# Graph attention on one core: the side matmuls of a slot ahead of its transposes

## The chip, the cores and the metric

The kernel runs on one core of a Trainium2 chip. Its time is the device time of one execution in microseconds (us); of several executions the median counts. Five engines work from programs of their own and meet at semaphores: TensorE (PE in the profile, PEld for its weight loads), VectorE (DVE), ScalarE (ACT), GpSimd (POOL) and SyncE (SP), which here issues the DMAs.

## The reference

Eight graphs of 1024 nodes with 512 features each go through one attention layer with 16 heads of 32 columns. The adjacency matrix is added to the scores twice.

```python
h = jnp.maximum(_layernorm(x, axis=-1), 0.0)
q = split_heads(h @ Wq.T); k = split_heads(h @ Wk.T); v = split_heads(h @ Wv.T)
a = jnp.einsum('bhnd,bhmd->bhnm', q, k) * D ** (-0.5) + (adj + adj)[:, None]
row_nonzero = jnp.any(a != 0, axis=-1, keepdims=True)
a = jnp.where(row_nonzero, a, -jnp.inf)
p = jax.nn.softmax(a, axis=-1)                 # NaN becomes 0
o = jnp.einsum('bhnm,bhmd->bhnd', p, v)
return x + o.transpose(0, 2, 1, 3).reshape(B, N, D) @ Wo.T
```

## The kernel before

A unit is one head of one tile of 128 rows of one graph: 1024 scores per row. A graph has 128 units, the program 1024. The units run through slots, one slot per unit number u, and each engine's program is written out by hand, slot by slot.

For unit u, PE makes the scores (`scores`, L617: two matmuls of 512 columns, into PSUM banks 0 to 3 in turn). VectorE adds the adjacency and takes the row's maximum in one pass (L816). ScalarE takes the exponential and its sum (L747). PE transposes the 128x1024 probabilities in eight steps into banks 4 and 5 (`turn_probs`, L627); ScalarE copies the first four to SBUF (L756), VectorE the last four (L826). Before the first and the fifth transpose PE waits until the copy of the unit before has emptied the bank. After eight units, in a product slot (u divisible by 8), 64 small matmuls multiply the probabilities by V (`times_v`, L642). Two slots later the reciprocal sums are transposed too (`turn_rec`, L652), for the normalisation on VectorE (L891) in the fourth.

PE works ahead: in slot u it makes the scores of unit u+2. A product slot makes two units' scores, and the slot behind it none.

Everything else that PE has to do is cut into side pieces, 384 of them, each spread over a fixed range of slots (`PIECES`): projections k and q (twelve matmuls of 512 columns, mostly three a slot, L671), sums z of the scores (L687, one slot), projections v (24 of 256 columns, L680), transposes ln of the normalised input (L692, one slot) and the output projection out (L704). All pieces use one PSUM bank, number 7. So the first matmul of a piece waits until the piece before has been evacuated:

```python
if part == 0 and n:
    pe.wait_ge(s_evac, n)
```

ScalarE evacuates k, q, v and ln (L773, L775, L765, L777), VectorE z and out (L877, L881, L884). Both do it at the beginning of the slot after the piece's last one, which in their programs is behind their copy of that last slot's transposes. For ScalarE:

```python
for u in range(UNITS + TAIL):
    for n, kind, g, i in finished_at(u - 1):
        evacuate(n, kind, g, i)
    ...
    for w in units_of([u]):
        copy_turned(w)
```

The order on PE in a slot is: scores, transposes of the unit, a second unit's scores and the product by V in a product slot, transposes of the reciprocals, the part of the side piece.

Of the kernel before, what the change touches and what calls it, by code (L numbers as in the profile page):

```python
# [117 lines left out]
def splits_before(n):  # L118

    return sum(kind in SPLIT for _, kind, _, _ in PIECES[:n])  # L120
# [6 lines left out]
def parts_at(slot):  # L127
    return [(n, p[0].index(slot), len(p[0]), *p[1:]) for n, p in enumerate(PIECES) if slot in p[0]]
# [6 lines left out]
def beside_product(u):  # L135

    return u > 0 and u % PAIR == 0


def units_of(units):  # L140

    return [u for u in units if u < UNITS]


def scores_in(u):

    if beside_product(u):
        ahead = [u + LEAD], [u + LEAD + 1]
    else:
        ahead = [] if beside_product(u - 1) else [u + LEAD], []  # L150
    return [units_of(units) for units in ahead]


def product_at(slot, u):

    n = (u - slot) // PAIR - 1
    return [n] if (u - slot) % PAIR == 0 and 0 <= n < PRODUCTS_ALL else []


def unit(u):  # L160

    g, s = divmod(u, UPG)
    return g, s // HPG, s % HPG
# [5 lines left out]
def adj_attention_block(nc, x, adj, wq, wk, wv, wo, y):  # L169
    with ExitStack() as ctx:  # L170
# [104 lines left out]
        def _(sp):  # L275
# [159 lines left out]
            for u in range(UNITS + TAIL + 1):  # L435
# [31 lines left out]
                for _, part, _, kind, x_of, i in parts_at(u + 4):  # L467
                    if kind == "out" and part == 0 and x_of + 1 < B:
                        load_heads(x_of, i)
                for _, part, _, kind, x_of, i in parts_at(u + 1):  # L470
                    if kind == "out" and part == 0 and x_of + 1 < B:
                        load_residual(x_of, i)
# [132 lines left out]
        def _(pe):  # L605
            def scores(u):

                g, t, h = unit(u)
                if u >= 2:
                    pe.wait_ge(s_max, u - 1)  # L610
                if u % UPG == 0:
                    pe.wait_ge(s_kst, 16 * ROWS4 * (g + 1))
                    pe.wait_ge(s_qst[0], 16 * ROWS4 * (g + 1))
                if u % UPG == UPG // 2:
                    pe.wait_ge(s_qst[1], 16 * ROWS4 * (g + 1))
                for half in range(2):
                    mm = pe.matmul(ps[:, 2 * (u % 2) + half, :], q_stack[:, h, t * P:(t + 1) * P],  # L617
                                   k_stack[:, g % 2, h, half * HALF:(half + 1) * HALF], start=True, stop=True)
                mm.then_inc(s_qk, 1)

            def turn_probs(u):
                pe.wait_ge(s_exp, u + 1)
                for half in range(2):
                    if u:
                        pe.wait_ge(s_copy[half], u)
                    for c in range(4):
                        mm = pe.transpose(ps[:, 4 + half, c * P:(c + 1) * P],  # L627
                                          prob[:, u % DEEP, (4 * half + c) * P:(4 * half + c + 1) * P], ident[:])
                    mm.then_inc(s_turn, 1)

            def times_v(n):

                g = n // 4
                if n:
                    pe.wait_ge(s_norm, n)
                pe.wait_ge(s_copy[0], PAIR * (n + 1))
                pe.wait_ge(s_copy[1], PAIR * (n + 1))
                if n % (NP // VH) == 0:
                    pe.wait_ge(s_evac, NUMBER["v", n // (NP // VH), NT // TPV - 1] + 1)
                for c in range(MC):  # L640
                    for h in range(HPG):
                        mm = pe.matmul(ps[h * HD:(h + 1) * HD, 6, 0:2 * P],  # L642
                                       v_sb[:, g // 2 % VH, c, (g % 2) * P + h * HD:(g % 2) * P + (h + 1) * HD],
                                       probT[:, h, c, :], start=(c == 0), stop=(c == MC - 1))
                    if c == MC // 2 - 1:
                        mm.then_inc(s_pv1, 1)
                mm.then_inc(s_pv, 1)

            def turn_rec(n):
                pe.wait_ge(s_rec, n + 1)  # L650
                for j in range(2):
                    mm = pe.transpose(rec_out[:, j * P:(j + 1) * P],  # L652
                                      rec_rep[:, j * HPG:(j + 1) * HPG].rearrange("p h d -> p (h d)"), ident[:])
                mm.then_inc(s_rt, 1)

            def piece(n, part, parts, kind, g, i):

                if part == 0 and n:
                    pe.wait_ge(s_evac, n)
                steps = [(c, p) for c in range(DC) for p in PRODUCTS]  # L660
                here = range(part * len(steps) // parts, (part + 1) * len(steps) // parts)
                if kind in QK_WEIGHTS:

                    which = QK_WEIGHTS.index(kind)
                    if i == 0 and part == 0:
                        pe.wait_ge(s_wp[which], 16 * (g + 1))
                    if g % G == 0 and kind == "k" and part == 0:
                        pe.wait_ge(s_lo, splits_before(NUMBER["ln", g // G, (i + 1) * NT // 2 - 1] + 1))
                    for k in here:
                        c, (pw, ph) = steps[k]  # L670
                        mm = pe.matmul(side_bank, w_proj[:, which, pw, c, :], hT[ph][:, c, i * HALF:(i + 1) * HALF],  # L671
                                       start=(k == 0), stop=(k == len(steps) - 1))
                elif kind == "v":

                    if i == 0 and part == 0:
                        pe.wait_ge(s_wv, 16 * (g + 1))
                    for k in range(part * TPV * len(steps) // parts, (part + 1) * TPV * len(steps) // parts):
                        j, (c, (pw, ph)) = k // len(steps), steps[k % len(steps)]
                        rows = slice((TPV * i + j) * P, (TPV * i + j + 1) * P)
                        mm = pe.matmul(side_bank[:, j * VW:(j + 1) * VW], hT[ph][:, c, rows], w_v[:, pw, c, :],  # L680
                                       start=(k % len(steps) == 0), stop=(k % len(steps) == len(steps) - 1))
                elif kind == "z":

                    q_raw = raw[:, splits_before(NUMBER["q", g, i]) % RAWS, :]
                    pe.wait_ge(s_kheads, g + 1)
                    for j in range(NT // 2):
                        mm = pe.matmul(side_bank[:, j * HPG:(j + 1) * HPG], q_raw[:, j * P:(j + 1) * P],  # L687
                                       k_heads[:, g % 2, :], start=True, stop=True)
                elif kind == "ln":
                    pe.wait_ge(s_xn, g * NT + i + 1)  # L690
                    for c in range(DC):
                        mm = pe.transpose(side_bank[:, c * P:(c + 1) * P], x_ln[:, i % 2, c * P:(c + 1) * P], ident[:])  # L692
                else:

                    rows = slice(i * P, (i + 1) * P)
                    if part == 0 and g + 1 < B:
                        pe.wait_ge(s_oin[i % 2], 32 * (g * (NT // 2) + i // 2 + 1))
                    elif part == 0:
                        pe.wait_ge(s_oend, 32)
                        pe.wait_ge(s_olo, g * NP + (G - 1) * 4 + i // 2 + 1)  # L700
                    for k in here:
                        c, (pw, po) = steps[k]
                        heads = o_in[:, i % 2, po, c, :] if g + 1 < B else hT[po][:, c, rows]
                        mm = pe.matmul(side_bank, heads, w_out[:, pw, c, :],  # L704
                                       start=(k == 0), stop=(k == len(steps) - 1))
                if part == parts - 1:
                    mm.then_inc(s_piece, 1)
# [17 lines left out]
            for u in range(UNITS + TAIL):  # L725
                ahead, further = scores_in(u)
                for w in ahead:
                    scores(w)
                for w in units_of([u]):
                    turn_probs(w)  # L730
                for w in further:
                    scores(w)
                for n in product_at(0, u):
                    times_v(n)
                for n in product_at(2, u):
                    turn_rec(n)
                for n, part, parts, kind, g, i in parts_at(u):
                    piece(n, part, parts, kind, g, i)


        @block.scalar
# [214 lines left out]
```

## Time and profile before

| what | us |
|---|---|
| median of 3 runs | 2825.66 |
| lowest and highest | 2823.49, 2826.49 |
| the profiled execution | 2824.34 |
| its span, first to last instruction | 2822.6 |
| PE busy | 2737.6 (97%) |
| VectorE busy | 2147.9 (76%) |
| ScalarE busy | 1966.2 (70%) |
| GpSimd busy | 745.5 (26%) |

The busy times say how full an engine is, and PE's are modelled, since matmuls are pipelined. The chain of waits is followed back from the last instruction and names what each moment hung on. The timeline gives the start and length of single instructions; where an instruction waited, the idle time before it and what ended it stand behind it in brackets. PE runs every float32 matmul of small tiles in more than one step, so the sums z are four matmuls in the program and eight in the trace.

### The profile page before, as it was taken

How to read it: one execution, taken by the hardware profiler on the slowest of the kernel's cores; microseconds unless marked ns; L12 is line 12 of the kernel's file. 1: busy time of each engine (PE TensorE's matmuls, PEld its weight loads, DVE VectorE, ACT ScalarE, POOL GpSimd, SP SyncE). 2: the span in 40 equal slices, each digit the busy share in tenths (PEclk: the TensorE clock that was granted, in tenths of full speed). 3: DMA queues.
4: the chain of work that ended last, by engine and by line, in shares of the span. 5: the costliest groups of instructions: out<-in, count | busy, mean ns of one | idle time of the engine just before them, and what ended most of it. 6: DMA issues, size and time to landing. Idle time of an engine off the chain costs nothing.

```text
span 2822.6 us, 60517 instructions
## 1 busy us (share of the span) xinstructions
PE 2737.6 (97%) x23360; PEld 2213.6 (78%) x23360; DVE 2147.9 (76%) x4165; ACT 1966.2 (70%) x3537; POOL 745.5 (26%) x1078
## 2 busy tenths in 40 slices
PE   4799999999999999999999999999999999999998
PEld 3588688887888778788788888888788887888776
DVE  2487877778778777877778777778877878777785
ACT  2476877677777777777777677777777777777674
POOL 3231314122241222413223132322214122231100
PEclk7899999999999999999999999999999999999999
DMA  7576655677566856768557685577855687565762
GB/s 260 142 214 197 163 161 166 197 222 206 163 185 194 236 169 173 207 182 241 162 166 204 201 238 156 159 212 207 231 164 161 193 230 200 164 191 151 199 182 68
DMA packets 280476, 530.34 MB, mean 188 GB/s; under 512 B 21632, under 2 KB 119936, under 8 KB 278144
## 3 DMA queue, kind: packets, MB, share of 16 engines
q1 hardware_dynamic: 280192, 526.47, 65.6%
q8 instruction: 188, 3.08, 0.5%
q14 instruction: 96, 0.79, 0.1%
HBM read 404.75 MB, written 121.63 MB: 186 GB/s over the span
## 4 chain that ended last, share of the span: by engine, by line
PE 88%; DVE 8%; DMA 2%; issue 1%; ACT 1%; POOL 0%; SPq 0%; POOLq 0%; DVEq 0%
PE ps L627 28%; PE ps L642 16%; PE ps L617 15%; PE ps L671 12%; PE ps L680 7%; PE ps L704 6%; DVE prob L816 4%; DVE probT L826 2%; PE ps L687 2%; DMA x_ln<-in_x 1%; PE ps L652 1%; PE ps L692 1%; DVE o_norm L891 1%; DMA q_split<-qf 0%; DVE x_res L881 0%
## 5 line engine op out<-in xcount | busy, mean ns | idle before, releaser
L816 DVE CUSTOM_DVE_ANT_0 prob<-ps,adj_sb 128x1024 f32<-128x1024 f32 x1024 | 1249.0, 1221 | 282.9 <-PE ps L617 272.6
L747 ACT ACTIVATE prob<-prob,neg_max 128x1024 f32<-128x1024 f32 x1024 | 1181.0, 1153 | 201.5 <-DVE neg_max L816 200.1
L627 PE MATMUL ps<-ident,prob 128*128 128x128 f32 x8192 | 1082.5, 274 | 16.1 <-DVE probT L826 8.8
L627 PEld LDWEIGHTS ps<-ident,prob 128*128 128x128 f32 x8192 | 945.6, 140 | 184.9 <-issue 33.5
L826 DVE COPY probT<-ps 128x512 f32<-128x512 f32 x1024 | 702.8, 686 | 302.2 <-PE ps L642 181.3
L756 ACT COPY probT<-ps 128x512 f32<-128x512 f32 x1024 | 598.4, 584 | 373.8 <-PE ps L627 278.1
L617 PE MATMUL ps<-k_stack,q_stack 128*128 128x512 f32 x2048 | 662.2, 404 | 19.1 <-DMA q_stack<-q_split 18.6
L642 PE MATMUL ps<-probT,v_sb 128*32 128x256 f32 x8192 | 468.6, 381 | 0.0
L671 PE MATMUL ps<-hT_hi,w_proj 128*128 128x512 f32 x1024 | 443.4, 437 | 2.5 <-ACT raw L773 1.6
L617 PEld LDWEIGHTS ps<-k_stack,q_stack 128*128 128x128 f32 x2048 | 357.2, 189 | 75.1 <-issue 18.6
L642 PEld LDWEIGHTS ps<-probT,v_sb 128*32 128x32 f32 x8192 | 253.1, 110 | 200.3 <-issue 46.5
L569 POOL CAST o_hl<-o_norm 128x256 fp32r<-128x256 f32 x120 | 47.7, 398 | 926.5 <-DVE o_norm L891 926.5
L671 PEld LDWEIGHTS ps<-hT_hi,w_proj 128*128 128x128 f32 x1024 | 193.9, 189 | 45.3 <-issue 18.9
L680 PE MATMUL ps<-w_v,hT_hi 128*128 128x256 f32 x1024 | 211.4, 294 | 0.0
L671 PE MATMUL ps<-hT_lo,w_proj 128*128 128x512 f32 x512 | 201.4, 393 | 0.0
L704 PE MATMUL ps<-w_out,o_in 128*128 128x512 f32 x672 | 196.6, 414 | 0.0
L747 ACT ACTIVATION_READ_ACCUMULATOR prob<-prob,neg_max 128x1 f32 x1024 | 194.1, 190 | 0.0
L680 PEld LDWEIGHTS ps<-w_v,hT_hi 128*128 128x128 f32 x1024 | 163.4, 191 | 6.8 <-issue 6.2
L680 PE MATMUL ps<-w_v,hT_lo 128*128 128x256 f32 x512 | 150.0, 293 | 0.0
L704 PEld LDWEIGHTS ps<-w_out,o_in 128*128 128x128 f32 x672 | 113.7, 189 | 13.9
L546 POOL CAST kf<-raw 128x512 fp32r<-128x512 f32 x64 | 39.1, 610 | 294.3 <-ACT raw L773 291.1
L546 POOL CAST hT_hi<-raw 128x512 fp32r<-128x512 f32 x64 | 39.1, 612 | 265.1 <-ACT raw L777 265.1
(70 smaller groups left out, 1821.7 us busy)
## 6 DMA issues: line engine op xcount, KB each, us to landing
adj_sb<-in_adj SPq DMA_DIRECT2D x256, 512.0 KB, 4.4
k_stack<-k_split SPq DMA_DIRECT2D x128, 512.0 KB, 8.1
q_stack<-q_split SPq DMA_DIRECT2D x256, 256.0 KB, 5.6
x_ln<-in_x SPq DMA_DIRECT2D x132, 256.0 KB, 4.3
w_proj<-w_split SPq DMA_DIRECT2D x64, 512.0 KB, 4.0
k_split<-kf SPq DMA_DIRECT2D x64, 512.0 KB, 3.9
q_split<-qf SPq DMA_DIRECT2D x64, 512.0 KB, 5.8
o_split<-o_hl SPq DMA_DIRECT2D x120, 256.0 KB, 6.3
```

The costliest lines, as they stand in the source:

```text
L546: pool.tensor_copy(hi, whole).then_inc(s_hi, 1)
L617: mm = pe.matmul(ps[:, 2 * (u % 2) + half, :], q_stack[:, h, t * P:(t + 1) * P], k_stack[:, g % 2, h, half * HALF:(half + 1) * HALF], star ...
L627: mm = pe.transpose(ps[:, 4 + half, c * P:(c + 1) * P], prob[:, u % DEEP, (4 * half + c) * P:(4 * half + c + 1) * P], ident[:])
L642: mm = pe.matmul(ps[h * HD:(h + 1) * HD, 6, 0:2 * P], v_sb[:, g // 2 % VH, c, (g % 2) * P + h * HD:(g % 2) * P + (h + 1) * HD], probT[:, h ...
L671: mm = pe.matmul(side_bank, w_proj[:, which, pw, c, :], hT[ph][:, c, i * HALF:(i + 1) * HALF], start=(k == 0), stop=(k == len(steps) - 1))
L680: mm = pe.matmul(side_bank[:, j * VW:(j + 1) * VW], hT[ph][:, c, rows], w_v[:, pw, c, :], start=(k % len(steps) == 0), stop=(k % len(steps ...
L687: mm = pe.matmul(side_bank[:, j * HPG:(j + 1) * HPG], q_raw[:, j * P:(j + 1) * P], k_heads[:, g % 2, :], start=True, stop=True)
L704: mm = pe.matmul(side_bank, heads, w_out[:, pw, c, :], start=(k == 0), stop=(k == len(steps) - 1))
L747: act.activation(prob[:, u % DEEP, :], prob[:, u % DEEP, :], ACT.Exp, bias=neg_max[:, n % 2, u % PAIR:u % PAIR + 1], scale=-1.0, accum_out ...
L756: act.copy(probT[:, h, 0:4, (t % 2) * P:(t % 2 + 1) * P], ps[:, 4, :].rearrange("p (c n) -> p c n", n=P)).then_inc(s_copy[0], 1)
L816: dve.tensor_tensor_reduce(prob[:, u % DEEP, :], ps[:, 2 * (u % 2):2 * (u % 2) + 2, :].rearrange("p h m -> p (h m)"), adj_sb[:, tile % 2, ...
L826: dve.tensor_copy(probT[:, h, 4:8, (t % 2) * P:(t % 2 + 1) * P], ps[:, 5, :].rearrange("p (c n) -> p c n", n=P)).then_inc(s_copy[1], 1)
```

## The change

In slots that are not product slots, PE does the part of the side piece ahead of the unit's transposes: scores, transposes of the reciprocals where there are any, side part, transposes. In product slots the side part stays at the end. The transposes of the reciprocals move up with it; they fall in the second slot behind a product slot only. The programs of the other engines are not touched, nor are waits, buffers or the table of pieces.

```diff
                 ahead, further = scores_in(u)
                 for w in ahead:
                     scores(w)
+                for n in product_at(2, u):
+                    turn_rec(n)
+                if not beside_product(u):
+                    for n, part, parts, kind, g, i in parts_at(u):
+                        piece(n, part, parts, kind, g, i)
                 for w in units_of([u]):
                     turn_probs(w)
                 for w in further:
                     scores(w)
                 for n in product_at(0, u):
                     times_v(n)
-                for n in product_at(2, u):
-                    turn_rec(n)
-                for n, part, parts, kind, g, i in parts_at(u):
-                    piece(n, part, parts, kind, g, i)
+                if beside_product(u):
+                    for n, part, parts, kind, g, i in parts_at(u):
+                        piece(n, part, parts, kind, g, i)
```

`beside_product(u)` is true where u is a positive multiple of eight.

The first place is on PE in the first graph, in regular slots around the end of a q piece, a z piece of one slot, and the start of the next q piece. L617 are scores, L627 transposes, L671 parts of q, L687 is z. Before:

```order
L617 MATMUL ps<-k_stack,q_stack 128x512 x2
L627 MATMUL ps<-ident,prob 128x128 x8
L671 MATMUL ps<-hT_hi,w_proj 128x512
L671 MATMUL ps<-hT_lo,w_proj 128x512
L671 MATMUL ps<-hT_hi,w_proj 128x512
L617 MATMUL ps<-k_stack,q_stack 128x512 x2
L627 MATMUL ps<-ident,prob 128x128 x8
L687 MATMUL ps<-k_heads,raw 128x4 x4
L617 MATMUL ps<-k_stack,q_stack 128x512 x2
L627 MATMUL ps<-ident,prob 128x128 x8
```

And the same three slots now:

```order
L617 MATMUL ps<-k_stack,q_stack 128x512 x2
L671 MATMUL ps<-hT_hi,w_proj 128x512
L671 MATMUL ps<-hT_lo,w_proj 128x512
L671 MATMUL ps<-hT_hi,w_proj 128x512
L627 MATMUL ps<-ident,prob 128x128 x8
L617 MATMUL ps<-k_stack,q_stack 128x512 x2
L687 MATMUL ps<-k_heads,raw 128x4 x4
L627 MATMUL ps<-ident,prob 128x128 x8
```

Between the last matmul of a piece and the first of the next stood scores and transposes, in this order; now it is transposes and scores.

The second place is on PE at a product slot that ends with a part of a q piece, and the slot behind it; L642 is the product by V. Before:

```order
L627 MATMUL ps<-ident,prob 128x128 x8
L617 MATMUL ps<-k_stack,q_stack 128x512 x2
L642 MATMUL ps<-probT,v_sb 32x256 x32
L671 MATMUL ps<-hT_hi,w_proj 128x512
L671 MATMUL ps<-hT_lo,w_proj 128x512
L671 MATMUL ps<-hT_hi,w_proj 128x512
L627 MATMUL ps<-ident,prob 128x128 x8
L671 MATMUL ps<-hT_hi,w_proj 128x512
L671 MATMUL ps<-hT_lo,w_proj 128x512
L671 MATMUL ps<-hT_hi,w_proj 128x512
```

And now:

```order
L627 MATMUL ps<-ident,prob 128x128 x8
L617 MATMUL ps<-k_stack,q_stack 128x512 x2
L642 MATMUL ps<-probT,v_sb 32x256 x32
L671 MATMUL ps<-hT_hi,w_proj 128x512
L671 MATMUL ps<-hT_lo,w_proj 128x512
L671 MATMUL ps<-hT_hi,w_proj 128x512 x2
L671 MATMUL ps<-hT_lo,w_proj 128x512
L671 MATMUL ps<-hT_hi,w_proj 128x512
L627 MATMUL ps<-ident,prob 128x128 x8
```

The parts of the two slots stand back to back, with no transposes between them.

On ScalarE nothing moved. Around the end of a q piece its program reads, before and now: exponentials (L747), copy of the transposes (L756), evacuation of the piece (L777 is that of ln, L775 of q), the next exponentials:

```order
L747 ACTIVATE prob,row_sum<-prob,neg_max 128x1024
L756 COPY probT<-ps 128x4x128
L775 ACTIVATE raw<-ps 128x512
L747 ACTIVATE prob,row_sum<-prob,neg_max 128x1024
```

The evacuation stands behind the copy of the transposes of the slot in which the piece ended.

## Rows read from the trace of the kernel before

**Rows 1.** The page: busy time per engine, and the granted clock in 40 slices.

```profile
PE 2737.6 (97%) x23360; PEld 2213.6 (78%) x23360; DVE 2147.9 (76%) x4165; ACT 1966.2 (70%) x3537; POOL 745.5 (26%) x1078
...
PEclk7899999999999999999999999999999999999999
```

**Rows 2.** The chain of waits: start us, us, what; a q part, reciprocals' transposes.

```profile
1400.43 0.70 PE ps L671 x3
...
1414.52 0.22 PE ps L652 x2
```

**Rows 3.** The timeline of a regular slot: start us, us, engine, line, operation.

```profile
1402.99 0.63 PE L617 MATMUL ps<-k_stack,q_stack 128*128 128x512 f32 x2
...
1403.46 1.04 PE L627 MATMUL ps<-ident,prob 128*128 128x128 f32 x8
1403.66 1.22 DVE L816 CUSTOM_DVE_ANT_0 prob<-ps,adj_sb 128x1024 f32<-128x1024 f32 x1 [0.20 <-PE ps L617]
...
1404.09 0.59 ACT L756 COPY probT<-ps 128x512 f32<-128x512 f32 x1
...
1404.25 0.47 PE L671 MATMUL ps<-hT_hi,w_proj 128*128 128x512 f32 x1
...
1404.81 0.69 DVE L826 COPY probT<-ps 128x512 f32<-128x512 f32 x1
1405.02 0.63 PE L617 MATMUL ps<-k_stack,q_stack 128*128 128x512 f32 x2
1405.22 0.60 ACT L775 ACTIVATE raw<-ps 128x512 f32<-128x512 f32 x1 [0.54 <-PE ps L671]
```

**Rows 4.** The timeline behind a product slot: transposes, VectorE's copy that waits for them.

```profile
1411.42 1.07 PE L627 MATMUL ps<-ident,prob 128*128 128x128 f32 x8
...
1412.53 0.69 DVE L826 COPY probT<-ps 128x512 f32<-128x512 f32 x1 [0.76 <-PE ps L627]
```

**Rows 5.** The timeline where both copying engines are late: each copy, its engine's next operation.

```profile
1398.64 0.58 ACT L756 COPY probT<-ps 128x512 f32<-128x512 f32 x1
...
1398.88 0.68 DVE L826 COPY probT<-ps 128x512 f32<-128x512 f32 x1
1399.11 1.16 ACT L747 ACTIVATE prob<-prob,neg_max 128x1024 f32<-128x1024 f32 x1
...
1399.47 1.22 DVE L816 CUSTOM_DVE_ANT_0 prob<-ps,adj_sb 128x1024 f32<-128x1024 f32 x1
```

**Rows 6.** The timeline at the start, where pieces stand back to back.

```profile
67.55 0.60 ACT L773 ACTIVATE raw<-ps 128x512 f32<-128x512 f32 x1 [3.09 <-PE ps L671]
68.04 0.19 ACT L773 ACTIVATION_READ_ACCUMULATOR raw<-ps 128x1 f32 x1
...
70.95 0.39 PE L671 MATMUL ps<-hT_hi,w_proj 128*128 128x512 f32 x1
71.38 0.60 ACT L775 ACTIVATE raw<-ps 128x512 f32<-128x512 f32 x1 [3.15 <-PE ps L671]
...
72.03 1.05 PE L687 MATMUL ps<-k_heads,raw 128*128 128x4 f32 x8 [0.69 <-ACT raw L775]
73.12 0.17 DVE L877 COPY a_sum<-ps 128x16 f32<-128x16 f32 x1 [39.64 <-PE ps L687]
...
73.35 0.50 PE L671 MATMUL ps<-hT_hi,w_proj 128*128 128x512 f32 x1 [0.27 <-DVE a_sum L877]
...
73.69 0.39 PE L671 MATMUL ps<-hT_lo,w_proj 128*128 128x512 f32 x1
```

**Rows 7.** Groups by line: the evacuation of out; shapes, count, busy us, mean ns, idle before.

```profile
L881 DVE TENSOR_TENSOR x_res<-ps,x_res 128x512 f32<-128x512 f32 x56 | 38.7, 691 | 0.0
```

**Rows 8.** Line 627 up to 2640 us: its engine's idle time before it, times.

```profile
  issue: 26.7, 78
  DVE probT L826: 19.5, 68
```

**Rows 9.** Busy time of PE, PEld, DVE, ACT, POOL in a stretch; clock, DMA, GB/s.

```profile
2660.00:2822.00 162.00, 148.27 (x1192) 112.47 (x1188) 115.30 (x218) 97.76 (x169) 9.05 (x16) 1.00 0.45 135
```

## The prediction

> **What bounds the kernel now.** I read the page's first block, then the chain of waits, then the timeline of a few slots, then the waits of single lines. TensorE (PE) is busy 97% of the span and is granted its upper clock after the first slices [rows 1]; the chain that ends last runs nearly unbroken through PE's blocks [rows 2]. What moves the time is therefore PE: a pause that PE does not have today is added in full, and nothing else counts.
>
> A regular slot of unit u has three blocks on PE. S is the scores of unit u+2 (two 128x512 matmuls), T the eight transposes of unit u, P a part of the running side piece. In rows 3, S starts at 1402.99, T at 1403.46, P at 1404.25, the next S at 1405.02: 0.47, 0.79 and 0.77, a slot of 2.03. The chain gives the same P only 0.70 [rows 2]; the other 0.07 is the first weight load behind the transposes, and whatever follows T has to pay it.
>
> Two queues follow T. ScalarE copies T's first half from 0.63 after T's start (1403.46 to 1404.09), and its next operation starts 0.47 after the copy's start (1398.64 to 1399.11) [rows 3, 5]. VectorE, when it waits for T, starts its copy of the second half 1.11 after T's start (1411.42 to 1412.53), and its next operation 0.59 after that (1398.88 to 1399.47) [rows 4, 5]. Only then, in the order of their own code, comes the evacuation of a piece that ended in this slot: on ScalarE for k, q, v and ln, on VectorE for z and out. And the first matmul of the next piece waits for exactly that evacuation, since all pieces share one PSUM bank.
>
> Today this wait is free. The piece ends a slot, so T's copy on ScalarE is over before the piece is, the evacuation starts at once (1405.22, at the piece's end) and runs beside the next slot's S and T [rows 3].
>
> **The change part by part.** No instruction is added or removed on any engine; PE's blocks go from S, T, P to S, P, T, in product slots (every eighth) they stay. The sum of PE's own work stays too: the 0.07 passes from P to S.
>
> The reciprocals' transposes (0.22, rows 2) move ahead of P and T of their slot. They cost nothing there: their input is made by VectorE in the product slot, two slots before. ScalarE's copy of them only becomes ready earlier.
>
> The cost is the evacuation. Count from the start of T in the slot where a piece ends. PE comes to the next piece after T (0.79) and S (0.47 and the 0.07): at 1.33. The evacuation on ScalarE starts at 0.63 + 0.47 = 1.10 and takes 0.60; the next matmul starts 0.05 after its end (71.38 + 0.60 = 71.98 to 72.03, rows 6), so at 1.75. For k it carries an accumulator read that ends 0.68 after its start (67.55 to 68.04 + 0.19), so 1.83. On VectorE it starts at 1.11 + 0.59 = 1.70: z takes 0.17 and PE goes on 0.06 later (73.29 to 73.35), at 1.93; out takes 0.69 [rows 7], so 2.45. After a wait the first matmul of 512 columns also takes 0.34 to the second (73.35 to 73.69) where 0.70 / 3 = 0.23 is normal: 0.11 more.
>
> The schedule in the code has 369 places where a scheduled piece follows another. At 56 the next one starts in a product slot, behind 64 matmuls of probabilities by V, at 21 there is an empty slot between, one lies after the last unit: no pause. The other 291, each wait less 1.33:
> - v to v and ln to out: 1.75 - 1.33 + 0.11 = 0.53, 57 times, 30.2 us. q to z (small matmuls, no 0.11): 0.42, 46 times, 19.3.
> - k to the next k or q: 0.61, 31 times, 18.9.
> - Where the next piece starts two slots behind a product slot, the reciprocals' 0.22 cover part: k 0.39, 16 times, 6.2; v 0.31, 15 times, 4.7.
> - z to a piece of matmuls: 1.93 - 1.33 + 0.11 = 0.71, 38 times, 27.0; z to ln 0.60, 7 times, 4.2.
> - out to ln: 1.12, 18 times, 20.2; out to k 1.23, 6 times, 7.4.
> - A piece that ends in a product slot: the next slot has no S and now begins with P, so two pieces stand back to back. Evacuation starts 0.04 after the last matmul's end (71.34 to 71.38), then 0.60 and 0.05; unhindered the next matmul would have started 0.39 - 0.23 = 0.16 before that end; and the 0.11: 0.96, 41 times (v, ln, two of out), 39.4. For z, whose eight end at 72.03 + 1.05 = 73.08, 0.27 + 0.16 + 0.11 = 0.54, 16 times, 8.6.
>
> Together 186 us. Bounds: PE's wait could be short by the jitter of one operation in a queue, or long by one more operation ahead of the evacuation; I take 30% either way, 130 to 242.
>
> A second, smaller cost: in a product slot T comes right behind the T and S of the slot before. Its second half (four transposes later, 1.33 + 0.44 = 1.77) needs VectorE's copy, done at 1.11 + 0.69 + 0.06 = 1.86: 0.09, in the 122 product slots that have a piece ahead of them, 11 us.
>
> A gain: today T sometimes waits, because it stands right behind S and the copies of the unit before are late, above all after an evacuation. Up to 2640 us weight loads of that line sit idle 26.7 us in 78 waits and 19.5 in 68 [rows 8]. With P between, most go. But a weight load that idles 0.34 (26.7 / 78) delays the matmuls by less. Bounds 0 and 46; I take 20.
>
> What is late next, once PE waits: nothing that feeds it. VectorE's slot is 1.15 (max to copy, 1403.66 to 1404.81) + 0.59 = 1.74 against 2.03 [rows 3, 5], and it can start the max of the next unit while PE waits. SP's and POOL's queues keep their order.
>
> Sum: 186 + 11 - 20 = 177. The profiled execution took 2824.3 us (span 2822.6); 2824 + 177 = 3001, and with the median 1.3 us above it, 3002.
>
> The Trainium skill weighs in at one place: the restart. "TensorE: Matmul & The Clock Gate", section "Step-by-step: what each phase is for", says that PE's queue pulls weight loads ahead of matmuls in flight; were that so past a wait, the 0.11 would vanish at some 220 places, and the time would be near 2978. The rows speak for the price: the matmul at 73.35 follows a wait, and its step to the next is 0.34 [rows 6]; I keep it.
>
> **The rivals.**
> - Not slower: the evacuation lands within 1.33 of T's start, so no pause arises, while the waits of T go: 2824 less 20 to 46, about 2790. It decides as soon as the evacuation of q or v ends by 1.28 instead of 1.70. For it: evacuations today are wholly covered by S and T. Against it: ScalarE takes its operations in order and the copy ahead of the evacuation cannot start before T's first half is there [rows 3]. To win, it would have to start 0.42 sooner, ahead of that copy.
> - Slower, but about half: pauses are partly given back, since in them both copying engines catch up, all 46 us of T's waits go, and the low bound of the pauses holds: 2824 + 130 - 46 = 2908, to 2935 if the 0.09 in product slots stay and a third of T's waits with them.
> - A new bound: T's copies now end a slot, and VectorE's chain (max, copy, max) no longer fits. At the full durations 1.22 + 0.08 + 0.69 = 1.99 it would still fit into 2.03; with 0.1 more in each of some 900 regular slots it adds 90: about 3090. Against it: the overlap read above leaves 0.29 free.
> - The clock: pauses of 0.4 to 1.2 us every few slots take the granted clock down to its lower level, 1.2 of 2.4 GHz. If a tenth of the span ran so, it would take twice as long: 280 us more, about 3280. Against it: between 2660 and 2822 us PE is busy only 148.27 of 162 us, in many short waits, at a granted clock of 1.00 [rows 9]; less was granted only in the first slices, at the program's start [rows 1]. The same page of the Trainium skill, section "What's actually happening", has the clock held down by default and released by activity; by that rule such a fall is possible.
>
> **How the numbers follow.** My forecast gets 0.82; not slower 0.03; the half 0.07; the new bound 0.05; the clock 0.03. The range is the pauses' bounds taken a little in, 2824 + 145 + 0 - 34 = 2935 up to 2824 + 242 + 11 - 7 = 3070; it leaves out the clock, not slower, most of the half and a part of the new bound. Differences under 0.2% (6 us) are about what a measurement of this kernel cannot tell from none. Faster by more than that has 0.02, within it 0.01, slower 0.97.
>
> **What would show it.** Right: PE's busy time near 2738 with its share near 91%; the lines of the pieces on PE (671, 680, 687, 692, 704, whose numbers the change leaves as they are) waiting some 160 to 190 us for the evacuations, in about 290 waits, longest for out to ln and after product slots; evacuations starting 0.47 after ScalarE's copy of the same slot; T's waits for copies fewer than 146. Each step falls by itself: pauses of under 0.3 us at q to z and v to v break the queue's arithmetic; pauses at T in regular slots mean a new bound; a granted clock under 0.95 after the start means the clock. A time under 2900 would make the cost term wrong, one under 2820 the whole reading.

## The result, and the profile after

The changed kernel takes 2995.12 us (median of 4 runs, 2993.25 to 2996.29); the kernel before, on the same chip, 2826.07 (2823.49 to 2827.84). The ratio is 1.06 with a 95% interval of 1.0587 to 1.0614. The span of the profiled execution grew from 2822.6 to 2993.6 us, by 171. In the code of the changed kernel TensorE's lines have the numbers they had; ScalarE's and VectorE's are four higher (L756 is now L760, L826 is L830, L877 is L881).

The page of the changed kernel: busy time by engine, the granted clock in 40 slices, and the shares of the chain that ended last.

```profile
PE 2804.6 (94%) x23360; PEld 2195.4 (73%) x23360; DVE 2141.2 (72%) x4165; ACT 1959.6 (65%) x3537; POOL 746.0 (25%) x1078
...
PEclk7899999999999999999999999999999999999999
...
PE 83%; ACT 6%; DVE 5%; issue 4%; DMA 2%; POOL 0%; SPq 0%; DVEq 0%; POOLq 0%; ACTq 0%
```

Against [rows 1] the busy times of VectorE, ScalarE and GpSimd are what they were, within 7 us, and the clock is the same slice for slice. The chain's line by engines reads PE 88%, DVE 8%, ACT 1% for the kernel before; ScalarE's share is now 6%. TensorE now waits for evacuations, as the next rows show.

What it waits for stands in the view of waits. Each row: engine and line that wait, the operation waited for, us in total, times, the longest. These are weight loads of side pieces, behind evacuations:

```profile
PEld ps L704 <- ACT raw L781: 39.1, 48, 0.9
PEld ps L680 <- ACT v_sb L769: 36.1, 48, 0.9
PEld ps L687 <- ACT raw L779: 34.4, 48, 1.1
PEld ps L671 <- ACT raw L777: 32.9, 49, 1.3
PEld ps L671 <- DVE a_sum L881: 25.1, 40, 0.8
...
PEld ps L692 <- DVE x_res L885: 24.3, 18, 1.3
...
PEld ps L680 <- DVE a_sum L881: 12.5, 15, 0.8
```

Every kind of piece is there, each behind the evacuation of the piece before it: 266 waits in these rows alone.

A regular slot in which k ends shows how one of them comes about. It is the timeline (start us, us, engine, line, operation; in brackets the idle time before it and who ended it), to be laid beside [rows 3].

```profile
1477.28 0.39 PE L671 MATMUL ps<-hT_hi,w_proj 128*128 128x512 f32 x1
...
1477.51 1.03 PE L627 MATMUL ps<-ident,prob 128*128 128x128 f32 x8
...
1478.14 0.59 ACT L760 COPY probT<-ps 128x512 f32<-128x512 f32 x1
...
1478.30 0.71 PE L617 MATMUL ps<-k_stack,q_stack 128*128 128x512 f32 x2
...
1478.63 0.60 ACT L777 ACTIVATE raw<-ps 128x512 f32<-128x512 f32 x1
1479.12 0.20 ACT L777 ACTIVATION_READ_ACCUMULATOR raw<-ps 128x1 f32 x1
...
1479.37 0.19 PEld L671 LDWEIGHTS ps<-hT_hi,w_proj 128*128 128x128 f32 x1 [0.80 <-ACT raw L777]
1479.37 0.50 PE L671 MATMUL ps<-hT_hi,w_proj 128*128 128x512 f32 x1 [0.36 <-ACT raw L777]
...
1479.71 0.40 PE L671 MATMUL ps<-hT_lo,w_proj 128*128 128x512 f32 x1
```

k's last matmul is over by 1477.67 (1477.28 + 0.39); yet its evacuation starts at 1478.63, because ScalarE's copy of the transposes stands ahead of it in ScalarE's program and could not start before 1478.14. The next piece starts 1.86 after the transposes (1479.37 - 1477.51), where 1.33 would have been the earliest.

Behind out the same happens on VectorE, and costs most:

```profile
1455.96 1.04 PE L627 MATMUL ps<-ident,prob 128*128 128x128 f32 x8
...
1457.03 0.69 DVE L830 COPY probT<-ps 128x512 f32<-128x512 f32 x1 [0.43 <-PE ps L627]
...
1457.64 0.68 DVE L885 TENSOR_TENSOR x_res<-ps,x_res 128x512 f32<-128x512 f32 x1
...
1458.38 0.51 PE L671 MATMUL ps<-hT_hi,w_proj 128*128 128x512 f32 x1 [0.92 <-DVE x_res L885]
```

### The profile page after: what moved, and what is told of

The parts are those of the page before. It is cut to its first block, busy times and chain, and to the rows that moved or that the text cites. A ratio compares the mean times of both kernels' runs of the same rounds, so it can differ in the third digit from the quotient of the medians.

```text
span 2993.6 us, 60517 instructions
## 1 busy us (share of the span) xinstructions
PE 2804.6 (94%) x23360; PEld 2195.4 (73%) x23360; DVE 2141.2 (72%) x4165; ACT 1959.6 (65%) x3537; POOL 746.0 (25%) x1078
## 4 chain that ended last, share of the span: by engine, by line
PE 83%; ACT 6%; DVE 5%; issue 4%; DMA 2%; POOL 0%; SPq 0%; DVEq 0%; POOLq 0%; ACTq 0%
PE ps L627 27%; PE ps L642 15%; PE ps L671 12%; PE ps L617 11%; PE ps L680 7%; PE ps L704 6%; PE ps L687 2%; DVE prob L820 2%; PE ps L692 1%; DVE probT L830 1%; ACT probT L760 1%; ACT raw L777 1%; ACT v_sb L769 1%; ACT raw L781 1%; DMA x_ln<-in_x 1%
## 5 line engine op out<-in xcount | busy, mean ns | idle before, releaser
L830 DVE COPY probT<-ps 128x512 f32<-128x512 f32 x1024 | 707.4, 691 | 736.9 <-PE ps L627 575.2
L760 ACT COPY probT<-ps 128x512 f32<-128x512 f32 x1024 | 600.7, 587 | 750.7 <-PE ps L627 687.0
L627 PE MATMUL ps<-ident,prob 128*128 128x128 f32 x8192 | 1077.8, 274 | 7.2 <-DVE probT L830 3.7
L627 PEld LDWEIGHTS ps<-ident,prob 128*128 128x128 f32 x8192 | 934.2, 141 | 151.8 <-issue 45.4
L617 PE MATMUL ps<-k_stack,q_stack 128*128 128x512 f32 x2048 | 724.9, 435 | 16.9 <-DMA q_stack<-q_split 16.4
L642 PE MATMUL ps<-probT,v_sb 128*32 128x256 f32 x8192 | 468.6, 380 | 0.9 <-DVE probT L830 0.9
L671 PE MATMUL ps<-hT_hi,w_proj 128*128 128x512 f32 x1024 | 416.0, 417 | 35.3 <-DVE a_sum L881 13.6
L642 PEld LDWEIGHTS ps<-probT,v_sb 128*32 128x32 f32 x8192 | 253.5, 110 | 200.2 <-issue 46.7
L617 PEld LDWEIGHTS ps<-k_stack,q_stack 128*128 128x128 f32 x2048 | 310.0, 191 | 17.9 <-issue 16.5
L671 PEld LDWEIGHTS ps<-hT_hi,w_proj 128*128 128x128 f32 x1024 | 193.9, 189 | 127.0 <-ACT raw L777 32.9
L671 PE MATMUL ps<-hT_lo,w_proj 128*128 128x512 f32 x512 | 203.0, 397 | 0.0
L704 PEld LDWEIGHTS ps<-w_out,o_in 128*128 128x128 f32 x672 | 120.0, 188 | 62.9 <-ACT raw L781 39.1
```

The lines of the kernel that those rows point to most:

```text
L627: mm = pe.transpose(ps[:, 4 + half, c * P:(c + 1) * P], prob[:, u % DEEP, (4 * half + c) * P:(4 * half + c + 1) * P], ident[:])
L642: mm = pe.matmul(ps[h * HD:(h + 1) * HD, 6, 0:2 * P], v_sb[:, g // 2 % VH, c, (g % 2) * P + h * HD:(g % 2) * P + (h + 1) * HD], probT[:, h ...
L704: mm = pe.matmul(side_bank, heads, w_out[:, pw, c, :], start=(k == 0), stop=(k == len(steps) - 1))
L760: act.copy(probT[:, h, 0:4, (t % 2) * P:(t % 2 + 1) * P], ps[:, 4, :].rearrange("p (c n) -> p c n", n=P)).then_inc(s_copy[0], 1)
L830: dve.tensor_copy(probT[:, h, 4:8, (t % 2) * P:(t % 2 + 1) * P], ps[:, 5, :].rearrange("p (c n) -> p c n", n=P)).then_inc(s_copy[1], 1)
```

## The experiments

Two theories were put to the test. By the queue theory, the prediction's, a pause is the time that an evacuation stands behind T's copy in an engine's program. By the rival, the distance theory, it comes from TensorE's new order itself (two pieces with T and S between them, where S and T stood), whatever the copying engines' order. T, S and P are the blocks of the prediction: transposes, scores, part of a piece. The kernel before ran on the same chip each time: 2824.88 beside the first four, 2825.86 beside the other four. Each kernel's change is against the changed kernel, but for the reciprocals' alone.

**Evacuations ahead of the copies.** In slots of the new order, ScalarE and VectorE evacuate a piece in its own last slot, ahead of their copies of that slot's transposes. TensorE's program is the changed kernel's. `piece_first(u)` is true here in every slot that is not a product slot.

```diff
+                if piece_first(u):
+                    for n, kind, g, i in finished_at(u):
+                        evacuate(n, kind, g, i)
                 for w in units_of([u]):
                     copy_turned(w)
...
-                for n, kind, g, i in finished_at(u - 1):
-                    evacuate(n, kind, g, i)
+                if not piece_first(u - 1):
+                    for n, kind, g, i in finished_at(u - 1):
+                        evacuate(n, kind, g, i)
```

> The changed order on TensorE, but in regular slots ScalarE and VectorE evacuate a piece that ends in the slot ahead of their copies of that slot's transposes. Queue theory (the pauses come from the evacuation standing behind the copy in the engines' own order): the 234 regular pauses, 138 us of the sum, go; the 57 places behind a product slot with 48 us and the 0.09 in product slots stay, the waits of the transposes stay away: 2824 + 48 + 11 - 20 = 2863 us, 2845 to 2885. Rival, distance theory (the pause comes from the piece ending nearer to its successor, or from the blocks' new order itself, whatever the queues): it stays at 2995.

Measured: 2869.66 us, 1.0153 of before (1.0136 to 1.0170). 125 of the 169 us are gone with TensorE's order untouched, so the distance theory falls. The timeline of a slot in which k ends (lines are 7 higher here on ScalarE, 5 on TensorE):

```profile
1419.05 1.03 PE L632 MATMUL ps<-ident,prob 128*128 128x128 f32 x8
...
1419.54 0.61 ACT L784 ACTIVATE raw<-ps 128x512 f32<-128x512 f32 x1
...
1419.85 0.71 PE L622 MATMUL ps<-k_stack,q_stack 128*128 128x512 f32 x2
...
1420.12 0.60 ACT L767 COPY probT<-ps 128x512 f32<-128x512 f32 x1
...
1420.40 0.39 PE L676 MATMUL ps<-hT_hi,w_proj 128*128 128x512 f32 x1
```

Evacuation and copy have changed places, and the next piece starts 1.35 after the transposes and not 1.86, with no restart (0.39 long, not 0.50). What is left of the waits is mostly the back-to-back kind behind product slots (of the 24 for a_sum, 16):

```profile
PEld ps L709 <- ACT raw L788: 22.2, 24, 0.9
...
PEld ps L676 <- DVE a_sum L892: 16.5, 24, 1.5
PEld ps L685 <- ACT v_sb L776: 13.2, 15, 0.9
```

Behind z, pauses stay: from T's start to the next piece, seven places where q follows take 2.59 instead of 1.335 and the other 38 keep 0.04 to 0.30, together 13.6 us. For the seven, the last section shows what VectorE was held by.

**The same on ScalarE alone.** VectorE keeps its late evacuations, z and out.

> As e1, but on ScalarE alone (k, q, v, ln); VectorE evacuates z and out behind its copy as in the changed kernel. Queue theory: only ScalarE's regular pauses go, 30.2 + 19.3 + 18.9 + 6.2 + 4.7 = 79 us: 2995 - 79 = 2916 us, 2900 to 2935, and the waits for a_sum and x_res keep their 0.3 to 0.9 us of idle time each. Distance theory: 2995.

Measured: 2921.55, 1.0341 (1.0326 to 1.0357). Moving ScalarE's evacuations gives 73.6 us, moving VectorE's too the other 51.9 (2921.55 - 2869.66). In the waits, VectorE's rows have the counts of the changed kernel (a_sum 40 and 15 times; x_res, not shown, 18 and 6):

```profile
PEld ps L676 <- DVE a_sum L892: 33.9, 40, 2.1
...
PEld ps L685 <- DVE a_sum L892: 14.3, 15, 1.1
```

Their totals grew, though, from 25.1 and 12.5. Start to start, the pauses behind z make 37.6 us here and 27.3 in the changed kernel, so ScalarE's own pauses were worth some 84 us (73.6 + 10.3).

**The pieces back to back parted.** The slot behind a product slot goes back to the old order on TensorE (it has no S, so the new order set two pieces side by side there). Alone first:

```diff
+def piece_first(u):
...
+    return not beside_product(u) and not beside_product(u - 1)
...
-                if not beside_product(u):
+                if piece_first(u):
...
                     for n, part, parts, kind, g, i in parts_at(u):
                         piece(n, part, parts, kind, g, i)
...
-                if beside_product(u):
+                if not piece_first(u):
```

> The changed kernel, but in the slot behind a product slot TensorE keeps the order of before; other engines untouched. Queue theory: only the 57 places where two pieces stood back to back lose their pause, 39.4 + 8.6 = 48 us: 2995 - 48 = 2947 us, 2935 to 2960. Distance theory: about the same, 2947, so this run sizes the term and does not tell the theories apart.

Measured: 2951.00, 1.0442 (1.0426 to 1.0458): 57 places were worth 44.1 us, where 48.0 had been reckoned (39.4 + 8.6). The waits' counts fall by just these places: v 48 to 33, ln 48 to 24, z before k or q 40 to 24.

**Both together.** Evacuations ahead of the copies and the slots behind product slots in the old order.

> As e1, and in the slot behind a product slot TensorE keeps the order of before (transposes, then the side part), so that two pieces no longer stand back to back. Queue theory: the 48 us of those 57 places go as well, but a piece that ends in that slot is followed after scores and the reciprocals' transposes only, some 0.25 us at 32 places: 2863 - 48 + 8 = 2823 us, 2800 to 2840, so about the time of before. Distance theory: about 2950.

Measured: 2836.33, 1.0038 (1.0023 to 1.0052): inside the range on record, but 13 above the value expected and 11 over before. The 13 are the pauses behind z that stayed in the first experiment too (13.7 us here, start to start) and that no sum had. A piece that ends in the slot behind a product slot has only S and the reciprocals' transposes ahead of its successor; from those transposes to the successor it is 9 us more in all than in the first experiment, and 8 were expected. At the top of its waits stands T itself:

```profile
PEld ps L632 <- issue: 54.1, 164, 1.0
...
PEld ps L676 <- DVE a_sum L892: 10.8, 8, 1.5
```

T's weight loads wait 164 times here, 126 of them ahead of the first transpose of a product slot, where T comes right behind T and S of the slot before. The changed kernel has this joint too (119 times), and the expectation had counted it with 11 us.

**New order only in the middle of pieces.** TensorE takes the new order only in slots whose part is neither the first nor the last of its piece, 317 slots. No piece then comes sooner behind the one before than it did in the kernel before, so no evacuation is late; what the new order costs or gives by itself remains.

```diff
+def piece_first(u):
...
+    return not beside_product(u) and all(0 < part < parts - 1 for _, part, parts, *_ in parts_at(u))
...
-                if not beside_product(u):
+                if piece_first(u):
...
-                if beside_product(u):
+                if not piece_first(u):
```

> The new order only in slots where a piece neither begins nor ends (nor in product slots); all other slots as before, the engines' programs as before. Queue theory: no evacuation is late, so no pause at a piece's start; a slot in the new order followed by one in the old has transposes, scores, transposes, whose second half waits 0.09 us for VectorE at some 240 places, 22 us: 2826 + 22 = about 2845 us, 2820 to 2860. Rival (the new order of the blocks costs in itself, in every slot that has it, 169 us over some 850 slots, 0.2 us each): some 350 such slots, 70 us, about 2895.

Measured: 2850.78, 1.0088 (1.0073 to 1.0103), 26 us over before; the rival's 2895 falls. The cost is at the joints: 227 of the 317 slots are followed by one of the old order, which puts T, S and T in a row, and 25.9 / 227 = 0.11 each. The starts agree: at these 227 T to T takes 1.365, where 1.335 is normal, and from the second T to the next block it is 0.865, where 0.792 is normal (medians), 0.10 together. T's waits show it as well:

```profile
PEld ps L632 <- issue: 82.9, 280, 0.8
...
PEld ps L632 <- DVE probT L837: 32.6, 61, 0.8
```

In the kernel before the same two rows of the whole span have 33.5 us in 97 waits and 26.3 in 68.

**The reciprocals' transposes alone.** The kernel before, with only that loop moved ahead of the unit's transposes.

```diff
+                for n in product_at(2, u):
+                    turn_rec(n)
                 for w in units_of([u]):
                     turn_probs(w)
...
-                for n in product_at(2, u):
-                    turn_rec(n)
```

> The kernel before with the reciprocals' transposes alone moved ahead of the unit's transposes. Both theories: no change, 2826 us within 4, since their input is two slots old.

Measured: 2826.37, 1.0001 (0.9992 to 1.0010). That part of the change costs nothing, as predicted.

**Evacuations later still.** ScalarE's evacuations are put one place further back, behind the exponentials, which last 1.15.

```diff
-                for n, kind, g, i in finished_at(u - 1):
-                    evacuate(n, kind, g, i)
...
                         probs(w)
+                for n, kind, g, i in finished_at(u - 1):
+                    evacuate(n, kind, g, i)
```

> The changed kernel with ScalarE's evacuations one exponential later in its own order (behind probs of unit u+1 instead of ahead of it). Queue theory: at the 166 regular places where ScalarE evacuates, the pause grows by one exponential, 1.15 us from its start to the next operation: 2995 + 191 = 3186 us, 3150 to 3210; pauses for z and out and those behind product slots stay. Distance theory: the order on ScalarE is not what decides, 2995.

Measured: 3230.84, 1.1427 (1.1412 to 1.1443). The distance theory's 2995 falls again; the queue theory has the direction and its sum is 45 us short, outside its range. The steps themselves are as expected: the next piece starts 2.89 after T for v (expected 1.75 + 1.15 = 2.90), 2.90 for q to z, 2.99 for k. Most of the missing part is the clock. The timeline around one q to z, and two stretches (span, busy time of PE, PEld, DVE, ACT and POOL, granted clock, DMA share, GB/s):

```profile
1701.75 0.59 ACT L779 ACTIVATE raw<-ps 128x512 f32<-128x512 f32 x1
...
1702.39 1.05 PE L687 MATMUL ps<-k_heads,raw 128*128 128x4 f32 x8 [1.40 <-ACT raw L779]
...
1703.31 1.57 PE L627 MATMUL ps<-ident,prob 128*128 128x128 f32 x8
```

```profile
1698.00:1702.00 4.00, 2.99 (x20) 2.29 (x18) 3.85 (x8) 3.60 (x7) 1.14 (x2) 1.00 0.15 20
1704.00:1706.00 2.00, 1.99 (x8) 1.27 (x7) 1.00 (x3) 1.72 (x3) 1.92 (x3) 0.50 0.37 135
```

After a pause of 1.40 and eight matmuls of 4 columns the granted clock goes from 1.00 to 0.50, its lower level of 1.2 GHz, and the transposes take 1.57 instead of 1.03. Over the run the mean granted clock is 0.974 against 0.990 in the changed kernel; 0.016 of 3231.6 us is 52 us, a bound on what the clock cost. Compared block by block with the changed kernel, up to unit 1000, 40 us of the growth lie in the stretches at the lower clock and 198 outside of them, of which 195 are pauses ahead of a piece (191 expected).

**New order in every slot, evacuations ahead of the copies.** Product slots too get the order scores, reciprocals, piece, transposes, a second unit's scores, product by V. T, S and T then never stand in a row, and a piece that ends in a product slot has the product by V before its successor.

```diff
-                if not beside_product(u):
-                    for n, part, parts, kind, g, i in parts_at(u):
-                        piece(n, part, parts, kind, g, i)
+                for n, part, parts, kind, g, i in parts_at(u):
+                    piece(n, part, parts, kind, g, i)
...
-                if beside_product(u):
-                    for n, part, parts, kind, g, i in parts_at(u):
-                        piece(n, part, parts, kind, g, i)
```

On ScalarE and VectorE the evacuations move as in the first experiment, with `piece_first(u)` true in every slot.

> Built from what the queue theory says: side parts ahead of the transposes in all slots, product slots too, so that no pieces stand back to back and no transposes follow transposes with scores alone between; and all evacuations ahead of the copies of the slot in which the piece ends, on both engines. Queue theory: no pauses, and the waits of the transposes stay away: 2826 - 20 = 2806 us, 2795 to 2825, faster than both kernels. Distance theory: slower than before, above 2950.

Measured: 2809.45, 0.9940 (0.9927 to 0.9952): faster than the kernel before, by 16.4 us, and the fastest of all. Two rows of its waits, and TensorE in a product slot that ends a piece ln:

```profile
PEld ps L632 <- issue: 16.8, 43, 1.0
...
PEld ps L632 <- DVE probT L835: 6.6, 16, 0.6
```

```profile
1000.53 0.61 PE L697 MATMUL ps<-ident,x_ln 128*128 128x128 f32 x4
1000.97 1.04 PE L632 MATMUL ps<-ident,prob 128*128 128x128 f32 x8
1001.77 0.71 PE L622 MATMUL ps<-k_stack,q_stack 128*128 128x512 f32 x2
1002.41 3.66 PE L647 MATMUL ps<-probT,v_sb 128*32 128x256 f32 x64
1006.00 1.20 PE L709 MATMUL ps<-w_out,o_in 128*128 128x512 f32 x4
```

The piece out starts behind the last product matmul, with no wait. So the gain that the prediction took off its sum does exist: the two rows of T's waits, 97 and 68 times in the kernel before, fall to 43 and 16. In the changed kernel the late evacuations outweighed it. The 13.5 us of pauses behind z are still in this kernel. The Trainium skill, "Perfetto Trace Analysis", section "Optimizing Tensor Performance", Matmuls, advises that independent groups of matmuls rotate through different PSUM banks, so that one's evacuation lies beside the next one's matmuls. Here one bank serves all pieces, and the last kernel shows the same overlap with other blocks' matmuls between the two. A second bank was not tried.

## Why the prediction was right, and where it was not

**The order arithmetic held.** From T's start to the first matmul of the next piece, medians over the trace:

| from, to | predicted us | measured us |
|---|---|---|
| no wait | 1.33 | 1.335 |
| v to v | 1.75 | 1.762 |
| ln to out | 1.75 | 1.775 |
| q to z | 1.75 | 1.773 |
| k to k or q | 1.83 | 1.864 |
| z to a piece of matmuls | 1.93 | 1.934 |
| z to ln | 1.93 | 1.984 |
| out to ln or k | 2.45 | 2.418 |

With the counts of the schedule, and the back-to-back places at the 48 us reckoned, these come to about 187 us, against 186 in the sum. The experiments size the terms apart: the evacuations in regular slots 125 (138 by the sum), of that ScalarE's 73.6 (79); the back-to-back places 44 (48). The first two are too small by what those kernels still lose behind z: with the 13.6 us that stay, the regular slots come to 139, and ScalarE's part to 84 with the 10.3 by which VectorE's pauses behind z grew. The 4 us missing at the back-to-back places were not attributed.

**The restart was there.** The first matmul of 512 columns after a wait has 0.337 to the second, where 0.233 is normal (1479.37 to 1479.71 above), and its weight load starts with it at 1479.37. By the rule that the prediction weighed beside it, that of the Trainium skill, "TensorE: Matmul & The Clock Gate", section "Step-by-step: what each phase is for", the time would have been near 2978; the measurement decides for the row: behind such a wait the weight load was not pulled ahead.

**The product slots' joints were there.** In them T, S and T take 1.367 from T to T, where 1.335 was wanted, and the second T 0.837 instead of 0.763 from its first to its last transpose: 0.11 each, predicted 0.09. The timeline shows one:

```profile
1465.27 1.03 PE L627 MATMUL ps<-ident,prob 128*128 128x128 f32 x8
...
1465.90 0.59 ACT L760 COPY probT<-ps 128x512 f32<-128x512 f32 x1 [0.30 <-PE ps L627]
...
1466.06 0.71 PE L617 MATMUL ps<-k_stack,q_stack 128*128 128x512 f32 x2
...
1466.34 0.69 DVE L830 COPY probT<-ps 128x512 f32<-128x512 f32 x1 [0.19 <-PE ps L627]
...
1466.60 0.91 PEld L627 LDWEIGHTS ps<-ident,prob 128*128 128x128 f32 x8 [0.27 <-issue]
1466.63 1.11 PE L627 MATMUL ps<-ident,prob 128*128 128x128 f32 x8
```

The prediction put all of it on VectorE's copy and the second half. Only 0.05 lies there, as a longer step behind the fifth transpose (0.155 for 0.109). The other 0.06 is at the first: T's first weight load starts 0.11 after ScalarE's copy of the unit before has ended (1465.90 + 0.59 to 1466.60), so T starts 0.03 late, and its first step is 0.03 longer. So the size was right with a second wait that the prediction did not have.

**The gain at T was mis-sized a little, and its sign in the profile missed.** The spans differ by 171; with 187 of pauses and 13 at the joints, 29 is left for the gain (25 with the back-to-back places at 44), where the sum took 20. This is a difference, not a measurement by itself; the kernel with the new order in every slot sizes it from below at 16.4, and at 30 with the 13.5 that it still loses behind z. The prediction also said that T's waits would become fewer than 146. Its engine's idle time up to 2810 us, which answers [rows 8]:

```profile
  issue: 38.2, 134
...
  DVE probT L830: 1.8, 7
```

141 times is fewer by the letter only. The regular slots' waits for VectorE's copy went (68 to 7), and waits at the new joints took their place: of the 134, 119 are ahead of the first transpose of a product slot.

**TensorE's busy time was wrong.** The prediction put it near 2738 us, 91% of the span, since no work is added; it is 2804.6 and 94%. The step that failed is that a pause shows as idle time. A matmul's end in the trace lies later than its successor can start: two matmuls of S last 0.63 in [rows 3], and T starts 0.47 after S does. Where S is followed by a pause, those 0.16 lie in it and count as busy; at some 290 places that is 46 us. The restart's 0.11 counts as busy too: at 220 places 24. Together that is 70, where 67 were measured. So q to z loses 0.44 from start to start (1.773 - 1.335) while the idle time before its matmuls averages 0.27, and TensorE's idle time grows by 104 us where the span grows by 171. By the same step another sign missed, the 160 to 190 us of waits in about 290: on the matmuls of the side pieces the waits for evacuations make 117 us in 268, and on their weight loads, in the seven rows above alone, 204 in 266. The Trainium skill says the same in general, "Perfetto Trace Analysis", section "Tensor Engine Instruction (MATMUL, LD_WEIGHTS)": TensorE's end times are estimated from the instruction's size, not observed.

**The rivals.** Not slower: fell, because the evacuation ends 0.4 to 1.1 after the next piece could start; it becomes true with the copying engines' order and the product slots changed too (0.9940). The half (2908 to 2935): fell, since the pauses came to their full sum. The new bound on VectorE: fell, as T's waits for its copy went down to 7. The clock: fell for this kernel, at a mean of 0.990 and [rows 1]'s slices, but with the evacuations put later still it came true in part.

## What to carry to other kernels

Moving a block earlier on the engine that produces a shared buffer does not free the buffer earlier: the engine that empties it does so at the place its own program gives, so both programs have to be moved together. A pause is priced by adding up the consumer's queue from the event that its oldest entry waits for, and it is read off start to start, not from busy shares. Here the same change on TensorE was worth 6% more time or 0.6% less, by where a handful of lines on ScalarE and VectorE stood and by whether two blocks of the same kind were left side by side.

## What was not expected of the hardware

Pauses of 0.4 to 1.1 us every few slots left the granted clock at 0.990. In the kernel with the evacuations put later still, it fell to 0.50 33 times between the program's start and its end, and the mean to 0.974; that cost some 40 us, beside 195 for the longer pauses themselves. The Trainium skill, "TensorE: Matmul & The Clock Gate", section "What's actually happening", has the clock held down by default and released by activity; that fall agrees with it. In that trace 28 of the falls come behind the start of a z that had waited 1.40 to 1.83 (46 places), and five at the start of a k that had waited 1.93 (seven places). None comes behind the 57 waits of about 1.40 before v and out, nor behind the 24 of about 1.5 before k and q. So a pause of 1.40 was not enough by itself here: the small matmuls of z went with most falls, and only the pauses of 1.93 had one without them.

Seven evacuations of z on VectorE come late by a cause that no term allowed for. In the kernel with both edits they stand behind a small operation of the normalisation, a 128x8 tensor_scalar (L880), and the next piece waits for them:

```profile
1279.32 1.28 POOL L555 TENSOR_TENSOR qf<-raw,qf 128x512 fp32r<-128x512 f32 x1
...
1279.46 1.17 DVE L880 TENSOR_SCALAR row_stats<-row_stats 128x8 f32<-128x8 f32 x1
...
1282.15 0.50 PE L676 MATMUL ps<-hT_hi,w_proj 128*128 128x512 f32 x1 [1.05 <-DVE a_sum L892]
```

The operation itself is short: in the kernel before, all eight take 0.16 to 0.17, with nothing running on GpSimd beside them. Here GpSimd started a tensor_tensor 0.14 earlier, and VectorE's operation ends 0.03 after it (1280.60 and 1280.63). All seven are so, in each of the four kernels with evacuations ahead of the copies (1.16 to 1.17 long). In the changed kernel the seven meet a shorter GpSimd operation, a cast, and take 0.32 to 0.34. So the operation seems to wait for GpSimd's to end; no run moved one without the other. The evacuations' new places shift GpSimd's work, which starts from them, and most of the 8.8 us that these seven places cost seems to come from there.
